# A graph layer and an attention layer in one program block, with the first attention batch's front and the last batch's normalisation moved earlier

### What is the reference?

```python
def layernorm(x, eps=1e-5):
    m, v = x.mean(-1, keepdims=True), x.var(-1, keepdims=True)
    return (x - m) / sqrt(v + eps)

# x (8, 1024, 256), adj (1024, 1024), all float32
y = einsum('nm,bmd->bnd', adj, x)
x = layernorm(x + einsum('bnd,do->bno', y, weight) + bias)

q, k, v = (x @ Wq + bq), (x @ Wk + bk), (x @ Wv + bv)     # heads: (8, 1024, 8, 32)
scores = einsum('bqhd,bkhd->bhqk', q, k) / sqrt(32)
scores = scores + (1.0 - adj) * -1e9
o = einsum('bhqk,bkhd->bqhd', softmax(scores), v)
out = layernorm(x + o @ Wo + bo)
```

### What was edited?

Both layers now stand in one block. Of the first layer's last batch, TensorE's second half of the weight product, VectorE's statistics and normalisation, and ScalarE's square root are issued from the second layer's code, in between the front of batch 0. The store of that batch's x1 rows moves behind batch 0's first placements on SyncE's queue, and the load of batch 0's residual rows behind its second placements as well. In the last batch, tiles 0 to 5 are aggregated and normalised apart from tiles 6 and 7, all by VectorE, and the result is stored in three pieces of 3, 3 and 2 tiles.

```diff
 # TensorE, layer 2, before the first attention
-            for f in range(XF):
+            for f in range(XF - 2):
                 turn_x1(0, f)
+            project_1(pe, B - 1, 1)
+            for f in range(XF - 2, XF):
+                turn_x1(0, f)
+            pe.wait_ge(h1_ready, NT // 2 * B)
 # VectorE: layer 1 ends with the two residual adds of the last batch, then layer 2
             for f in range(XF):
                 x1_low(0, f)
+            last_statistics(dve)
             for f in range(4):
                 qk_low(0, f)
+            last_normalise(dve)
             for f in range(VF):
                 values(0, f)
 # ScalarE, layer 2
             def x1_high(b, f):
+                if b == 0 and f == 0:
+                    act.wait_ge(h1_done, NT // 2 * B)
...
                 for f in range(4):
+                    if after is None and f == 2:
+                        last_roots(act)
                     qk_high(b, f)
 # SyncE, layer 2
-            sp.wait_ge(x1_stored, 16 * B)
-            residual(0)
-            place_first(sp, parts_placed, 0, 0)
-            place_second(0)
+            place_first(sp, parts_placed, 0, 0)
+            sp.wait_ge(x1_ready, B)
+            sp.dma_start(rows(x1_dram, B - 1), h[:]).then_inc(x1_stored, 16)
+            place_second(0)
+            sp.wait_ge(x1_stored, 16 * B)
+            residual(0)
             load_x1(1)
...
-            sp.wait_ge(normed, B)
-            sp.dma_start(rows(out, B - 1)[:, 0:POOL_SHARE], h[:, 0:POOL_SHARE]).then_inc(stored, 16)
-            sp.wait_ge(normed_by_dve, 1)
-            sp.dma_start(rows(out, B - 1)[:, POOL_SHARE:NT], h[:, POOL_SHARE:NT]).then_inc(stored, 16)
-            sp.wait_ge(stored, 16 * (B + 1))
+            for n, tiles in enumerate((slice(0, EARLY // 2), slice(EARLY // 2, EARLY), slice(EARLY, NT))):
+                sp.wait_ge(normed_by_dve, n + 1)
+                sp.dma_start(rows(out, B - 1)[:, tiles], h[:, tiles]).then_inc(stored, 16)
+            sp.wait_ge(stored, 16 * (B + 2))
 # VectorE, end of the last batch (EARLY = 6)
+                def finish(b, stats_left):
+                    for t in stats_left[:EARLY - NT]:
+                        statistics(b, t)
+                    aggregate(b, range(EARLY))
+                    residual(NT - 2)
+                    statistics(b, NT - 2)
+                    scale_and_shift(b, slice(0, EARLY))
+                    output(SETS - 1)
+                    normalise(range(0, EARLY // 2))
+                    normalise(range(EARLY // 2, EARLY))
+                    residual(NT - 1)
+                    statistics(b, NT - 1)
+                    aggregate(b, range(EARLY, NT))
+                    scale_and_shift(b + 1, slice(EARLY, NT))
+                    normalise(range(EARLY, NT))
```

More of the change, by code:

```diff
@@ L77, in build, with layer_norm_1 @@
         x1_loaded = sem(whole, "x1_loaded")
-        shared = (psum, ident, mask, w_hi, w_lo, b_rows, b_cols, eps, x1, h, fT_hi, fT_lo,
[L80 to L86, removed]
+        x1_ready = sem(whole, "x1_ready")
+        h1_done = sem(whole, "h1_done")
+        h1_ready = sem(whole, "h1_ready")
+        moments1_ready = sem(whole, "moments1_ready")
+        std1_ready = sem(whole, "std1_ready")
+        rstd1_ready = sem(whole, "rstd1_ready")
+        ones = sb(whole, "ones", [P, HD])
+        shared = (psum, ident, mask, w_hi, w_lo, b_rows, b_cols, eps, x1, h, fT_hi, fT_lo,
+                  mask_ready, x1_stored, x1_loaded, x1_ready, h1_done, h1_ready, moments1_ready, std1_ready, rstd1_ready, ones)
+        block = whole.enter_context(nc.Block())
+        first_layer = layer_norm_1(nc, block, sb, sem, x, adj, weights, biases, x1_dram, shared,
+                                   (B, N, D, NT, DC, HALVES, TPH, GROUPS, SCALE))
+        layer_norm_2(nc, block, sb, sem, x1_dram, out, shared, first_layer,
+                     (B, N, D, NT, DC, HALVES, TPH, HD, HG, GROUPS))
+def layer_norm_1(nc, block, sb, sem, x, adj, weights, biases, x1_dram, shared, sizes):
     B, N, D, NT, DC, HALVES, TPH, GROUPS, SCALE = sizes
     (psum, ident, mask, w_hi, w_lo, b_rows, b_cols, eps, x1, h, fT_hi, fT_lo,
-     mask_ready, x1_stored, x1_loaded) = shared
+     mask_ready, x1_stored, x1_loaded, x1_ready, h1_done, h1_ready, moments1_ready, std1_ready, rstd1_ready, ones) = shared
     CH = HALVES * DC
@@ L135, in layer_norm_1 @@
         yT_lo_ready = sem(ctx, "yT_lo_ready")
-        h_done = sem(ctx, "h_done")
-        h_ready = sem(ctx, "h_ready")
         stats_ready = sem(ctx, "stats_ready")
[L139 to L142, removed]
         passed = sem(ctx, "passed")
@@ L150, in turn_bank @@
             return f if f < NT else DC + (f - NT) % (8 - DC)
-        block = ctx.enter_context(nc.Block())
         @block.sync
@@ L189, in _ @@
             sp.dma_start(x1[:], rows(x1_dram, 0)).then_inc(x1_loaded, 16)
-            for b in (B - 2, B - 1):
-                sp.wait_ge(x1_ready, b + 1)
-                sp.dma_start(rows(x1_dram, b), h[:]).then_inc(x1_stored, 16)
+            sp.wait_ge(x1_ready, B - 1)
+            sp.dma_start(rows(x1_dram, B - 2), h[:]).then_inc(x1_stored, 16)
         @block.gpsimd
@@ L247, in roots @@
             def roots(b):
-                act.wait_ge(moments_ready, b + 1)
-                act.activation(std[:], moments[:, :, 1], ACT.Sqrt, bias=eps[:, 0:1]).then_inc(std_ready, 1)
+                act.wait_ge(moments1_ready, b + 1)
+                act.activation(std[:], moments[:, :, 1], ACT.Sqrt, bias=eps[:, 0:1]).then_inc(std1_ready, 1)
             for f in range(NT // 2):
@@ L282, in _ @@
             batch(B - 1, 1, None, True)
-            roots(B - 1)
         @block.vector
@@ L302, in residual @@
                 h2 = xin[:, u, 2 * w:2 * w + 2, :]
-                dve.wait_ge(h_done, HB * b + w + 1)
+                dve.wait_ge(h1_done, HB * b + w + 1)
                 dve.tensor_tensor(h2, psum[:, CH + w, :].rearrange("p (t d) -> p t d", t=2), h2, ALU.add) \
-                   .then_inc(h_ready, 1)
+                   .then_inc(h1_ready, 1)
             def statistics(b, u, w):
-                dve.wait_ge(h_ready, HB * b + w + 1)
+                dve.wait_ge(h1_ready, HB * b + w + 1)
                 for t in (2 * w, 2 * w + 1):
@@ L316, in moments_of @@
                     ins = dve.bn_aggr(moments[:, t, :], stats[:, t, :])
-                ins.then_inc(moments_ready, 1)
+                ins.then_inc(moments1_ready, 1)
             def normalise(b, u, stores):
-                dve.wait_ge(std_ready, b + 1)
-                dve.reciprocal(rstd[:], std[:]).then_inc(rstd_ready, 1)
-                dve.wait_ge(rstd_ready, b + 1)
+                dve.wait_ge(std1_ready, b + 1)
+                dve.reciprocal(rstd[:], std[:]).then_inc(rstd1_ready, 1)
+                dve.wait_ge(rstd1_ready, b + 1)
                 if stores is not None:
@@ L383, in _, with project @@
                 batch(2 * j + 1, 1, 2 * j)
-            second_half(B - 1, 1)
-            normalise(B - 1, 1, B - 1)
+            for w in range(HB // 2, HB):
+                residual(B - 1, 1, w)
+        def project(pe, b, half):
+            pe.wait_ge(yT_lo_ready, CH * b + DC * (half + 1))
+            for w in range(half * HB // 2, (half + 1) * HB // 2):
+                for t in range(2):
+                    cols = slice((2 * w + t) * P, (2 * w + t + 1) * P)
+                    for dc in range(DC):
+                        terms = split_terms(fT_hi[:, dc, cols], fT_lo[:, dc, cols], w0_hi[:, dc], w0_lo[:, dc])
+                        for n, (lhsT, rhs) in enumerate(terms):
+                            ins = pe.matmul(psum[:, CH + w, t * D:(t + 1) * D], lhsT, rhs,
+                                            start=(dc == 0 and n == 0), stop=(dc == DC - 1 and n == 2))
+                ins.then_inc(h1_done, 1)
         @block.tensor
@@ L413, in chunk @@
                     ins.then_inc(yT_done, 1)
[L415 to L426, removed]
             pe.wait_ge(ident_ready, 1)
@@ L439, in _ @@
             pe.wait_ge(w0_lo_ready, 1)
-            project(0, 0)
+            project(pe, 0, 0)
             chunk(0, 0, 3)
@@ L445, in batch @@
                 chunk(b, u, 0)
-                project(b - 1, 1)
+                project(pe, b - 1, 1)
                 chunk(b, u, 1)
                 chunk(b, u, 2)
-                project(b, 0)
+                project(pe, b, 0)
                 chunk(b, u, 3)
@@ L455, in _, with last_statistics, last_roots, last_normalise @@
                 batch(2 * j + 1, 1)
-            project(B - 1, 1)
-def layer_norm_2(nc, sb, sem, x1_dram, out, shared, sizes):
+        def last_statistics(dve):
+            dve.wait_ge(h1_ready, HB * B)
+            for t in range(NT // 2, NT):
+                dve.bn_stats(stats[:, t, :], xin[:, 1, t, :]).then_inc(stats_ready, 1)
+            dve.wait_ge(stats_ready, NT * B)
+            dve.sem_inc(passed, 1)
+            for t in range(NT):
```

(92 more changed lines are left out.)

### What does the profiler show before the change?

One profiled execution on the slowest core, in us unless ns is written; L12 is line 12 of the kernel. 1 busy time (PEld: TensorE's weight loads), 2 busy tenths in 40 slices (PEclk: granted clock), 3 DMA queues, 4 the chain that ended last, 5 costly groups with the idle time before them and its releaser, 6 DMA issues.

```text
span 1512.9 us, 40079 instructions
## 1 busy us (share of the span) xinstructions
PE 1453.9 (96%) x15936; PEld 1221.8 (81%) x15936; DVE 1160.8 (77%) x2420; ACT 1092.9 (72%) x2002; POOL 355.8 (24%) x549
## 2 busy tenths in 40 slices
PE   7999997999999999999999999999999999999996
PEld 6888886788878887888788878887888878887885
DVE  5544345788879887888698868886888688878886
ACT  4221211699779986998699859985998599868985
POOL 5232430221142114211421142114211421133111
PEclk9999999999999999999999999999999999999998
DMA  6112223700071007200630054003600360026000
GB/s 212 57 56 73 94 83 94 185 2 2 2 192 61 2 2 173 80 2 2 153 100 2 2 132 120 2 2 90 163 2 2 83 170 2 2 64 162 2 2 29
DMA packets 70818, 100.67 MB, mean 67 GB/s; under 512 B 10609, under 2 KB 53233, under 8 KB 70641
## 3 DMA queue, kind: packets, MB, share of 16 engines
q1 hardware_dynamic: 64496, 85.62, 20.9%
q0 software_dynamic: 6144, 12.60, 3.3%
HBM read 31.07 MB, written 16.78 MB: 32 GB/s over the span
## 4 chain that ended last, share of the span: by engine, by line
PE 69%; SPq 5%; ACT 3%; DVE 2%; DMA 2%; issue 1%; POOL 0%; DVEq 0%; POOLq 0%
PE psum L1059 27%; PE psum L1034 19%; PE psum L1080 17%; SPq L622 5%; PE psum L1003 2%; PE psum L994 2%; DMA q_parts<-probsT 2%; ACT probs L790 2%; PE psum L971 1%; PE psum L1066 1%; DVE psum L868 1%; DVE probsT L881 1%; DVE probsT L834 0%; ACT probsT L742 0%; ACT probsT L783 0%
## 5 line engine op out<-in xcount | busy, mean ns | idle before, releaser
L868 DVE CUSTOM_DVE_ANT_0 psum<-psum,mask 128x1024 f32<-128x1024 f32 x512 | 628.7, 1228 | 130.2 <-issue 112.9
L790 ACT ACTIVATE probs<-psum,far 128x1024 f32<-128x1024 f32 x512 | 572.6, 1118 | 61.8 <-DVE far L868 55.4
L1059 PE MATMUL psum<-ident,probs 128*128 128x128 f32 x4096 | 533.0, 272 | 0.5
L1059 PEld LDWEIGHTS psum<-ident,probs 128*128 128x128 f32 x4096 | 472.8, 140 | 68.7 <-issue 21.2
L1034 PE MATMUL psum<-k_parts,q_parts 96*128 96x512 f32 x1024 | 365.9, 438 | 21.9 <-DMA q_parts<-probsT 10.8
L776 ACT ACTIVATE probsT<-psum 128x512 f32<-128x512 f32 x512 | 304.8, 595 | 28.5 <-PE psum L1059 26.6
L1080 PE MATMUL psum<-probsT,v 128*32 128x128 f32 x8192 | 276.7, 276 | 3.1 <-ACT probsT L783 3.1
L881 DVE COPY probsT<-psum 128x512 f32<-128x512 f32 x384 | 260.0, 677 | 0.0
L1080 PEld LDWEIGHTS psum<-probsT,v 128*32 128x32 f32 x8192 | 208.2, 109 | 45.6 <-issue 44.3
L1034 PEld LDWEIGHTS psum<-k_parts,q_parts 96*128 96x128 f32 x1024 | 154.1, 189 | 83.7 <-issue 55.4
L697 POOL TENSOR_TENSOR recip_wide<-recip,ones 128x128 f32<-128x128 f32 x128 | 51.3, 401 | 638.1 <-DVE recip L886 638.1
(11 more groups left out here) (90 smaller groups left out, 1623.6 us busy)
## 6 DMA issues: line engine op xcount, KB each, us to landing
q_parts<-probsT SPq DMA_DIRECT2D x192, 64.0 KB, 2.9
k_parts<-probsT POOLq DMA_DIRECT2D x192, 64.0 KB, 2.7
q_parts<-q_staged SPq DMA_DIRECT2D x96, 128.0 KB, 2.9
k_parts<-x SPq DMA_DIRECT2D x96, 128.0 KB, 2.7
xin<-in_x SPq DMA_DIRECT2D x8, 1024.0 KB, 6.3
x_rows<-h SPq DMA_DIRECT2D x8, 1024.0 KB, 8.5
x<-x_rows SPq DMA_DIRECT2D x8, 1024.0 KB, 7.5
h<-x_rows SPq DMA_DIRECT2D x8, 1024.0 KB, 5.9
```

What stands on the lines that cost most here:

```text
L790: act.activation(probs[:, i % 2], slot(i), ACT.Exp, bias=far[:, i:i + 1], scale=-1.0, accum_out=sums[:, i // HG, i % HG:i % HG + 1]).then_ ...
L868: dve.tensor_tensor_reduce(slot(i), slot(i), mask[:, i // HG % NT, :], 1.0, FAR, ALU.add, ALU.min, far[:, i:i + 1]).then_inc(masked, 1)
L1059: ins = pe.transpose(psum[:, ring_bank(kind, i), t * P:(t + 1) * P], probs[:, i % 2, kt * P:(kt + 1) * P], ident[:])
```

### How long did it take before?

| what | value |
|---|---|
| timed runs, median | 1515.66 us |
| profiled execution, its own time | 1514.68 us |
| profiled execution, span | 1512.9 us |
| TensorE matmuls (PE) busy | 1453.9 us, 96% |
| VectorE (DVE) busy | 1160.8 us, 77% |
| ScalarE (ACT) busy | 1092.9 us, 72% |
| GpSimd (POOL) busy | 355.8 us, 24% |
| granted TensorE clock, mean | 0.994 |
| PE busy from 247.4 to 253.3 us | 0.00 us, clock 0.80 |
| PE busy from 253.3 to 257.0 us | 3.65 us, clock 0.50 |
| PE busy from 268.0 to 274.0 us | 3.70 us, clock 1.00 |
| second layer's first x1 evictions, ACT L736 | start 254.47 us, 0.60 us each |
| their low parts, DVE L827 | 0.69 us each |
| eight aggregates of one batch, DVE L316 | 0.64 us |
| std of the last batch, ACT L762 | start 1503.79 us, 0.30 us |
| stores of 1 MB, x_rows<-h, issue to landing | median 8.5 us |
| placements, q_parts<-probsT, issue to landing | median 2.9 us |

### Faster or slower?

Faster: a run takes 0.76% less time than it did.

The changed kernel takes 1503.13 us, the median of five runs (1501.52 to 1506.82), against 1515.66 us before. The ratio is 0.9924, 95% interval 0.991 to 0.9939: 11.5 us less (9.2 to 13.6), where about 11.4 were forecast; the two medians alone differ by 12.5 us. The profiled execution spans 1501.3 us instead of 1512.9 us. Busy times hardly move (PE 1451.3 us, DVE 1160.8, ACT 1091.2, POOL 354.4); what went is waiting.

What follows compares the result with a forecast made beforehand. The span was taken as TensorE's work plus its waits, so an earlier attention start or shorter tail counts in full. 7.7 + 3.7 = 11.4 us off 1515.66 gave about 1504 us, range 1499 to 1510.

Steps and rivals of the forecast that it cites:

- the front: Between the layers: first low part of q starts at about 251.9 instead of 259.60, 7.7 us earlier.
- the tail: End of the last batch: less normalising behind the last residual add and a smaller last store, put at 3.7 us.
- The missing join of the blocks and the half-speed transposes: Between layers: TensorE's 6.99 us idle and 3.64 us half-clock transposes; transposes would be done while TensorE otherwise waits.
- The first score moves by 7.7 us: Start of attention: placement queue's pace and landing stay, so the first score comes 7.7 us earlier, counting in full.
- VectorE's order: Last batch: add held back about 0.8 us, two tiles left behind it, store leaves near 1505 instead of 1507.16.
- what comes behind the last tile: End of span: last store holds 256 KB instead of 640 KB, most of the rest having gone already.
- The feared other way: Batch 0's residual load arrives late in set 2, holding TensorE several us: 1518 us; within 0.5% 0.18, slower 0.03.

### Why was the prediction right, and where its sizes were off?

The forecast was 1504 us; the measured median is 1503.13, and 0.9924 of 1515.66 is 1504.1. The main cause is the one it named. The attention can start only when the many small DMAs that place q's parts have landed, and the first of them waits for VectorE to write the low part of q's first projection. That work now runs while the first layer's last batch is still in VectorE's hands, so the DMAs leave 8.1 us earlier (252.25 instead of 260.38 us) and the first score comes 7.85 us earlier (265.70 instead of 273.55); and the last batch's end is 5.7 us shorter. With only the front changed the kernel was 8.5 us faster (5.6 to 11.4), with only the tail 5.2 us (3.5 to 6.7), with both 11.5 us (9.2 to 13.6).

- **The front, forecast 7.7 us by counting VectorE's work up to the first low part of q: right in mechanism and size at the first score.** The first low part was put at 251.9 us and started at 251.50. That the placements, and not TensorE, carry it was shown by two runs. With the last store of the first layer put back ahead of the placements and everything else left, TensorE waited 11.86 us for q, the first score came only at 274.36 us, and the kernel was only 2.9 us faster than before (1.2 to 4.7). With the statistics moved behind the first two low parts, the first placement left 0.66 us and the first score came 1.22 us earlier still, in one execution.
- **The missing join of the blocks and the half-speed transposes are not the main thing.** In the kernel before, TensorE idled 6.99 us and then took 3.64 us for the transposes at half clock. With one block but each engine finishing the first layer first, the first mask moved by only 1.7 of the 7.7 us: TensorE transposed early, then idled 5.84 us, and the low clock struck the first projection of q instead.
- **"The first score moves by 7.7 us" was taken to count in full; in the changed kernel's trace it did not quite.** The gain was 7.74 us at the first mask, 7.17 at the third and 5.92 at the last. The first 0.57 us went with the granted clock: 0.58 in the 3.0 us from the first score on, against 0.71 before, and the next projection took 2.58 instead of 2.02 us. This is not a fixed price of the change. TensorE had waited 3.31 us for the first placement instead of 2.30, but in the kernel that differs only in its last store it had waited 2.96 us, the clock was 0.73, the projection took 1.92 us, and 7.69 us were left at the third mask. What sets the clock there stays open. The other 1.2 us cannot be put down to the change either: over eight profiled executions with the same attention code, first to last mask took from 1216.0 to 1222.2 us.
- **The tail, forecast 3.7 us, measured 5.7: the mis-sized term was what comes behind the last tile.** Of VectorE's order the forecast made 2.2 us (the store leaving near 1505 instead of 1507.16), and it gave 2.2 us: from the last mask to the last normalised tile 16.00 us before, 13.83 after. The last residual add was held back 0.3 us, not 0.8 (11.06 us after the last mask instead of 10.72). But the stretch behind the last tile shrank from 6.06 to 2.55 us, 3.5 us, where the forecast left about 1.5, for which it gave no working. Two things make up the 3.5 us. From the last tile to the landing of the last store it took 4.37 us before (640 KB, 4.0 us from issue to landing) and 2.14 us after (256 KB, 2.1 us), 2.2 us less. And from that landing to the end it took 1.7 us before and 0.4 us after, 1.3 us less. This second part the forecast did not have, for it took the store to end the span. In the kernel before, it was GpSimd: its queue was done at 1512.7 us, 6.0 us after its last normalised tile and 1.3 us after SyncE was done with the store. The change took the last normalising away from GpSimd, and SyncE ends the span. With the front alone changed, and so the old tail, the end again came 1.3 us after the landing; with one store of 1 MB behind the last tile and GpSimd left out, 0.4 us after it. No run changed GpSimd's part alone; the 1.3 us are read from these traces.
- **The two errors cancel**: in the profiled executions the front kept 1.8 us less than forecast and the tail gave 2.0 us more. The total was right partly by that luck.
- **The feared other way, batch 0's residual load arriving late, did not come.** That load left at 288.37 us, after 48 placements, yet masking from the third to the 49th step kept its lead of 7.2 us, within 0.1 us, over the kernel before.

The Trainium skill, "DMA: Bandwidth & Descriptors", "Anatomy of one DMA", fits a transfer issued by GpSimd by about 2.0 us plus its bytes over 436 GB/s. By that an estimate for 256 KB is 2.6 us and for 1 MB 4.4 us. The stores here were issued by SyncE and took 2.1 and 4.8 us, so the fixed part is smaller and the rate lower in this kernel (an estimate from these two: 1.2 us plus the bytes over 290 GB/s); the measurement decides.

### What carries over to other kernels?

Where two stages join, look for the instruction that the first DMA of the next stage waits for, count the work of its engine up to it, and move everything else behind it, stores on the same queue included: here that was worth 7.9 us at the first score, while one block with every engine's work in its old order gave 1.7 us at the first mask. At the very end, leave as little as possible behind the last result that comes: work on what is there already, store it, keep the last transfer small, and see which engine's queue is done last, for it need not be the one that waits for the store. Size a transfer by one that ran alone, not by a median over transfers that overlapped: the stores of 1 MB of the kernel before had a median of 8.5 us, six of them right behind a load of 1 MB, while the two without one took 4.4 and 4.8 us.

### What did the runs show of the hardware that was not expected?

- GpSimd's queue was done 6.0 us after its last instruction. The entry DRAIN that closes its queue at the end of the block ended 6.0 us after that instruction in the kernel before (at 1512.7 us, after 1506.7), with the front alone (1508.0 after 1502.0), with the tail alone (1512.4 after 1506.4) and in the changed kernel (1500.6 after 1494.6), whether it had last normalised three tiles or made one low part of the attention's output. What it does in that time the traces do not show. At the join of the two blocks of the kernel before, DRAIN ended at 221.0 us, within 0.1 us of GpSimd's last instruction, so it is not a price of every join; there GpSimd had issued no DMA yet, and whether that is the reason was not tried.
- Issues of small DMAs took longer behind a large store. With 1 MB issued 0.4 us ahead on the same queue, pieces of the chain took 1.55 to 1.75 us until 7.9 us after the store was issued, against 0.60 us later on; 24 issues took 19.46 instead of 16.80 us. A load of 1 MB issued 3.1 us ahead of the placements, in the kernel before, did no such thing: it landed after 6.0 us, and the pieces beside it took 0.60 us. In the slow stretch GpSimd issued its 24 placements as well, and before it did not begin until 262.38 us. Which of the queue, the transfers' traffic and GpSimd's issues does it was not separated.
- The length of a short wait of TensorE did not tell the clock that followed. Waits for the first placement, and the granted clock in the 3.0 us from the first score on: 2.09 us and 0.56, 2.11 and 1.00, 2.19 and 0.73, 2.26 and 0.53, 2.30 and 0.71, 2.96 and 0.73, 3.31 and 0.58. So about 2 us of waiting can cost nothing or nearly all of the step from 2.4 to 1.2 GHz. From the first to the third mask it took 5.72 us at 1.00, 6.23 to 6.32 us at 0.71 to 0.73, and 6.88 to 6.89 us at 0.50 to 0.58. Behind the long waits, of 5.84, 6.99 and 11.86 us, the clock was 0.50 for the next 3.0 us each time. The Trainium skill, "TensorE: Matmul & The Clock Gate", "What's actually happening", says that the throttled state is the default and that activity releases it; behind the long waits the traces agree.
